# Six fused layers: weights requested a stage ahead, expert coefficients spread by DMA, key spreading and last sums moved between engines

### What is the reference?

```python
x = x + L0_xattn(layernorm(x), ctx_512)   # 16 heads of 16, causal: only 64 context rows count
x = x + L0_attn(layernorm(x))             # 16 heads, causal, with biases on q, k, v and out
x = x + L0_ffn(layernorm(x))              # quantised MLP, hidden 1024
x = x + L1_xattn(layernorm(x), ctx_512)   # 16 heads, all 1601 rows, rotary: the large attention
x = x + L1_attn(layernorm(x))             # 16 heads, causal, rotary
x = x + L1_ffn(layernorm(x))              # 16 experts, top 4, and a shared one

# L1_ffn
shared = silu_and_mul(x @ shared_gate_up_w.T) @ shared_down_w.T * sigmoid(x @ sgate_w.T)
routing = softmax(x @ gate_w.T);  topk_w, topk_ids = top_k(routing, 4)
for e in range(16):
    coef = sum(where(topk_ids == e, topk_w, 0), axis=-1)
    acc += (silu_and_mul(x @ w13[e].T) @ w2[e].T) * coef[:, None]
```

### Which lines change?

- The weights of each small attention and of the quantised MLP are requested a block earlier, into buffers that exist by then; engines wait for them where they first use them. `x` comes in two transfers, four tiles first. The quantised MLP's work buffers and four of the large attention's probability buffers reuse its raw weights' space.
- Second attention: ScalarE keeps the keys with two activations, and GpSimd spreads them over four heads with one multiplication by the head mask.
- Large attention: the passes with cosine and sine run in even batches only, two batches' worth in each; the sum and low-part passes sit at other key tiles; in the last batch VectorE adds the exponentials.
- Experts: the 17 coefficient rows are transposed, kept, written to DRAM, and from there read by DMA into each chunk's 128 partitions through five buffers. The share product, the ownership matrix and the split into three bf16 parts are gone. silu times up comes first, the coefficient's multiplication after it; the down product lags by 4 chunks, not 2.

```diff
 def small_attention
+            def spread_k(r, g):
+                pool.wait_ge(s_kT, r * SLOTS + g + 1)
+                pool.tensor_tensor(kbd[g][:, :, :, :], kT[g][:, :, :].unsqueeze(2).broadcast_to([P, DC, 4, P]),
+                                   head4[:, :].unsqueeze(1).unsqueeze(3).broadcast_to([P, DC, 4, P]), ALU.mult)\
+                    .then_inc(s_kbd, 1)
             if kind == "bias":
-                pool.wait_ge(s_boc, 1)
+                staggered(pool, ((root, 0), (root, 1), (add_bias, 0), (add_bias, 1), (root, 2), (spread_k, 0), (spread_k, 1)),
+                          ((root, 3), (add_bias, 2), (spread_k, 2)))
+                return
...
-            pe.wait_ge(s_zero, SLOTS * (nth + 1))
+            if kind != "bias":
+                pe.wait_ge(s_zero, SLOTS * (nth + 1))
+            pe.wait_ge(*loaded)
...
+                    if not is_first(r):
+                        act.wait_ge(s_kbd, upto(r - 1, g))
                     for c in range(DC):
-                        for i in range(4):
-                            last = act.activation(kbd[g][:, c, i, :], front[g][:, D + c * P:D + (c + 1) * P],
-                                                  ACT.Identity, bias=bk4[:, c, i:i + 1], scale=head4[:, i:i + 1])
+                        last = act.activation(kT[g][:, c, :], front[g][:, D + c * P:D + (c + 1) * P],
+                                              ACT.Identity, bias=w["bk"][:, c:c + 1])
+                    last.then_inc(s_kT, 1)
 def context_attention
-    SUM_AT = 3
-    KH_AT = 5
-    KL_AT = 6
+    SUM_AT = (4, 3)
+    EARLY_ROTATE_AT = (2, 3)
+    KH_AT = (6, 5)
+    KL_AT = (7, 6)
...
                 for kt in range(1, NKT):
-                    add(n, kt)
+                    if next:
+                        add(pool, n, kt)
                     if kt == NORM_AT and far and e == 1:
                         root(t + 2)
-                    if kt in (NORM_AT - 1, NORM_AT + 1) and far:
+                    if kt in EARLY_ROTATE_AT and more and e == 0:
+                        rotate(n + 2, EARLY_ROTATE_AT.index(kt))
+                    if kt in (NORM_AT - 1, NORM_AT + 1) and far and e == 0:
                         rotate(n + 3, kt // NORM_AT)
...
+                    if kt > 0 and not next:
+                        add(dve, n, kt)
 def experts_mlp
+            def write_coefficients(g):
+                sp.wait_ge(s_cTc, g + 1)
+                if g > 1:
+                    sp.wait_ge(s_hid, chunk(g - 1, 0))
+                sp.dma_start(kept[g % 2, :, :], coefT[:, :]).then_inc(s_write, 16)
+                sp.wait_ge(s_write, 16 * (g + 1))
+
+            def spread_coefficients(g, k):
+                n = chunk(g, k)
+                if n >= SHARES:
+                    sp.wait_ge(s_hid, n - SHARES + 1)
+                for e, row, end in owners(k):
+                    sp.dma_start(share[n % SHARES][row:end, :],
+                                 kept[g % 2, e:e + 1, :].broadcast_to([end - row, GW])).then_inc(s_share[n % SHARES], 16)
...
-                pe.matmul(share[:, :], ownerb[:, k, :], coefT[g % 2][:, :], start=True, stop=True).then_inc(s_share, 1)
...
-            def gated_product(g, k):
+            def pass_gate(g, k):
                 n = chunk(g, k)
                 dve.wait_ge(s_silu, n + 1)
-                dve.wait_ge(s_share, n + 1)
...
+                dve.tensor_tensor(passed[n % PASSED][:, :], silu[n % RING][:, :], up[n % 2][:, :], ALU.mult)\
+                    .then_inc(s_pass, 1)
+
+            def hidden(n):
+                dve.wait_ge(s_share[n % SHARES], arrivals(n))
+                dve.wait_ge(s_pass, n + 1)
+                if n >= HIDDEN:
+                    dve.wait_ge(s_down, n - HIDDEN + 1)
+                dve.tensor_tensor(hidT[n % HIDDEN][:, :], passed[n % PASSED][:, :], share[n % SHARES][:, :], ALU.mult)\
                     .then_inc(s_hid, 1)
...
-                    gated_product(g, k)
-                    hidden(g, k)
+                    pass_gate(g, k)
+                    if chunk(g, k) >= BEHIND:
+                        hidden(chunk(g, k) - BEHIND)
 def perceiver
-                w, pairs = attention_weights(sb, a, phase, kind)
-                load(nc, sem(f"s_{phase}_loaded"), pairs)
-                steps = small_attention(nc, sb, pb, sem, kind, phase, w, x_all, const, nth, steps)
+                steps = small_attention(nc, sb, pb, sem, "context", "a0", w0, x_all, const, 0, steps,
+                                        (s_a0, 16 * len(pairs0)))
+            with ExitStack() as stack:
+                sb, pb = holder(stack)
+                steps = small_attention(nc, sb, pb, sem, "bias", "a1", w1, x_all, const, 1, steps,
+                                        (s_a1, 16 * len(pairs1)), f0_pairs)
```

More of the change, by code:

```diff
@@ L133, in small_attention @@
         added = sb(f"{name}_added", [P, D])
-        bk4 = sb(f"{name}_bk4", [P, DC, 4])
+        kT = [sb(f"{name}_kT{g}", [P, DC, P]) for g in G]
     if kind == "rope":
@@ L181, in small_attention, with _ @@
     with nc.Block() as block:
+        @block.sync
+        def _(sp):
+            for dst, src, arrived in later:
+                sp.dma_start(dst, src).then_inc(arrived, 16)
         @block.gpsimd
@@ L197, in _ @@
                             .then_inc(s_ctx, 1)
[L198 to L204, removed]
+                    root(r, g)
         @block.tensor
@@ L214, in turn_x @@
                 if not is_first(r):
-                    pe.wait_ge(s_kbd, upto(r - 1, g))
+                    if kind == "bias":
+                        pe.wait_ge(s_kT, r * SLOTS + g - 1)
+                    else:
+                        pe.wait_ge(s_kbd, upto(r - 1, g))
                 for c in range(DC):
@@ L380, in keep_probT @@
                 act.copy(probT[g][:, 4:8, :], score[g][:, 1, :]).then_inc(s_pTc, 1)
+            if kind == "bias":
+                act.wait_ge(*loaded)
             if kind == "rope":
@@ L395, in _, with make_bias @@
                 dve.sem_inc(s_x, LEAD)
-            if kind == "bias":
-                dve.tensor_tensor(bk4[:, :, :], w["bk"][:, :].unsqueeze(2).broadcast_to([P, DC, 4]),
-                                  head4[:, :].unsqueeze(1).broadcast_to([P, DC, 4]), ALU.mult)
+            def make_bias(r, g):
+                dve.wait_ge(*loaded)
                 dve.wait_ge(s_bo, 1)
@@ L418, in turn @@
             def turn(r, g):
+                if is_first(r) and g == 0:
+                    dve.wait_ge(*loaded)
                 dve.wait_ge(s_qk, LEAD + upto(r, g))
@@ L457, in _ @@
                           ((shift, 1), (normalise, 4), (scale_heads, 0), (turn, 3), (gather, 5), (update_x, 0)),
+                          start)
+            elif kind == "bias":
+                staggered(dve, ((gather, 0), (gather, 1), (make_bias, 0), (normalise, 0), (normalise, 1), (gather, 2),
+                                (normalise, 2), (shift, 0), (gather, 3)),
+                          ((shift, 1), (normalise, 3), (scale_heads, 0), (gather, 4), (update_x, 0)),
                           start)
@@ L562, in context_attention @@
     RING = 4
-    prob = [sb(f"cx_prob{i}", [P, 2, QW]) for i in range(RING + 1)]
+    prob = [place.rearrange("p (u q) -> p u q", u=2) for place in room] + [sb("cx_prob4", [P, 2, QW])]
     acc = sb("cx_acc", [P, 2, QW])
@@ L663, in is_first, with add @@
         return isinstance(n, int) and n == 0
+    def add(engine, n, kt):
+        rows = slice(0, nk(kt))
+        engine.wait_ge(s_exp, n * 2 * NKT + 2 * kt + 2)
+        if kt == 1:
+            engine.wait_ge(s_sum, n)
+        else:
+            engine.wait_ge(s_acc, n * NSUM + kt - 1)
+        sofar = prob[0][rows, :, :] if kt == 1 else acc[rows, :, :]
+        engine.tensor_tensor(acc[rows, :, :], sofar, prob[slot(kt)][rows, :, :], ALU.add).then_inc(s_acc, 1)
     with nc.Block() as block:
@@ L1071, in batch @@
                         keep_kv(n + 1, 1 - e)
-                    if kt == KH_AT and more:
+                    if kt == KH_AT[e] and more:
                         keep_kh(n + 2)
@@ L1369, in quantised_mlp @@
     y1T = [sb(f"f0_y1T{g}", [P, DC, P], BF16) for g in G]
-    hid = [sb(f"f0_hid{g}", [P, FF]) for g in G]
-    scaled = [sb(f"f0_scaled{g}", [P, FF]) for g in G]
+    hid = [w1[:, 4 * g:4 * g + 4, :].rearrange("p i d -> p (i d)") for g in G]
+    scaled = [w2[:, g, :] for g in G]
     y2 = [sb(f"f0_y2{g}", [P, FF], BF16) for g in G]
@@ L1617 @@
 CE = E + 1
-PARTS = 3
 def experts_weights(sb, a):
@@ L1630, in experts_weights, with owners, experts_mlp @@
     pairs += [(wd[:, 7 * i:7 * i + 7, :], a["moe_wd"][:, 7 * i:7 * i + 7, :]) for i in range(NFC // 7)]
-    pairs += [(owner[:, :, :], a["moe_owner"])]
-    return (wgu, wd, wr, before, owner), pairs
-def experts_mlp(nc, sb, pb, sem, x_all, const, out, wgu, wd, wr, before, owner):
+    return (wgu, wd, wr, before), pairs
+def owners(k):
+    row, found = 0, []
+    while row < P:
+        e = min((k * P + row) // FE, E)
```

(106 more changed lines are left out.)

108 lines of the change are left out of this document (42 added, 66 removed).

### What does the profiler show before the change?

One profiled execution on the slowest core, in us unless ns is written; L12 is line 12 of the kernel. 1 busy time (PEld: TensorE's weight loads), 2 busy tenths in 40 slices (PEclk: granted clock), 3 DMA queues, 4 the chain that ended last, 5 costly groups with the idle time before them and its releaser, 6 DMA issues. The chain is left out here.

```text
span 2930.7 us, 46798 instructions
## 1 busy us (share of the span) xinstructions
PE 2696.7 (92%) x16937; PEld 1667.6 (57%) x16984; DVE 1573.9 (54%) x2432; ACT 1145.1 (39%) x2192; POOL 1243.2 (42%) x664
## 2 busy tenths in 40 slices
PE   6969568899999999999999999999869899999999
PEld 4646346556655665566566656655436455655555
DVE  4747575565566557556655665575359533332322
ACT  3647553354445434543544454445335211111110
POOL 1011013586677668767766776687600000000000
PEclk9979787999999999999999999999989899999999
DMA  1000400110111111110111110111040000000000
GB/s 47 0 17 0 155 1 24 58 58 29 45 40 52 34 34 51 45 40 28 57 37 37 40 57 28 45 40 34 1 199 0 1 1 8 1 8 0 1 8 7
DMA packets 27084, 100.34 MB, mean 34 GB/s; under 512 B 3904, under 2 KB 8640, under 8 KB 25216
## 3 DMA queue, kind: packets, MB, share of 16 engines
q1 hardware_dynamic: 25632, 97.60, 10.0%
q10 hardware_dynamic: 1376, 1.71, 0.2%
HBM read 57.68 MB, written 2.10 MB: 20 GB/s over the span
## 5 line engine op out<-in xcount | busy, mean ns | idle before, releaser
L736 POOL TENSOR_TENSOR cx_acc<-cx_acc,cx_prob 128x1024 f32<-128x1024 f32 (+1 forms) x352 | 836.0, 2375 | 329.2 <-ACT cx_prob L1029 315.1
L1029 ACT ACTIVATE cx_prob<-cx_st 128x512 f32<-128x512 f32 (+1 forms) x832 | 473.0, 595 | 485.9 <-PE cx_st L870 430.5
L1133 DVE TENSOR_REDUCE cx_mhalf<-cx_mx 128x1 f32<-128x804 f32 x512 | 480.6, 988 | 169.8 <-PE cx_mx L846 169.8
L881 PE MATMUL cx_av<-cx_prob,cx_kv 128*64 128x512 f32 (+1 forms) x1664 | 445.6, 614 | 0.0
L869 PE MATMUL cx_st<-cx_q,cx_k 128*128 128x512 f32 (+1 forms) x832 | 367.0, 441 | 4.2 <-ACT cx_prob L1029 3.5
L870 PE MATMUL cx_st<-cx_q,cx_k 128*128 128x512 f32 (+1 forms) x832 | 328.6, 395 | 0.0
L846 PE MATMUL cx_mx<-cx_kp,cx_q 128*128 128x402 f32 x1024 | 296.6, 376 | 19.5 <-DVE cx_mhalf L1133 18.4
L846 PEld LDWEIGHTS cx_mx<-cx_kp,cx_q 128*128 128x128 f32 x1024 | 167.4, 188 | 200.1 <-DVE cx_mhalf L1133 182.5
L1859 ACT ACTIVATE moe_silu<-moe_gate 128x512 f32<-128x512 f32 x112 | 66.9, 598 | 522.6 <-PE moe_gate L1767 522.6
L1945 DVE TENSOR_TENSOR moe_gated<-moe_silu,moe_share 128x512 f32<-128x512 f32 x112 | 77.0, 687 | 331.5 <-ACT moe_silu L1859 329.8
L869 PEld LDWEIGHTS cx_st<-cx_q,cx_k 128*128 128x128 f32 (+1 forms) x832 | 154.8, 186 | 169.7 <-ACT cx_prob L1029 127.7
(11 more groups left out here) (217 smaller groups left out, 3728.2 us busy)
## 6 DMA issues: line engine op xcount, KB each, us to landing
cx_k<-cx_kp SPq DMA_DIRECT2D x32, 804.0 KB, 3.9
cx_ctx<-in_cx_ctxN SPq DMA_DIRECT2D x32, 416.0 KB, 3.3
cx_ctxr<-in_cx_ctxrN SPq DMA_DIRECT2D x32, 416.0 KB, 3.9
cx_k<-cx_kp SPq DMA_DIRECT2D x32, 402.0 KB, 5.2
moe_wgu<-in_moe_wgu SPq DMA_DIRECT2D x7, 1024.0 KB, 12.9
moe_wd<-in_moe_wd SPq DMA_DIRECT2D x4, 896.0 KB, 24.3
x_all<-in_x SPq DMA_DIRECT2D x1, 2048.0 KB, 6.3
f_w<-in_f_w SPq DMA_DIRECT2D x2, 1024.0 KB, 5.9
```

Of the source, the lines that this page charges most:

```text
L736: pool.tensor_tensor(acc[rows, :, :], sofar, prob[slot(kt)][rows, :, :], ALU.add).then_inc(s_acc, 1)
L881: last = pe.matmul(av[DCX * p:DCX * p + DCX, :], kv[e][0:nk(kt), kt, :], prob[slot(kt)][0:nk(kt), p, :], start=(kt == 0), stop=(kt == NKT ...
L1029: act.activation(prob[slot(kt)][rows, p, :], st[p][rows, :], ACT.Exp).then_inc(s_exp, 1)
L1133: dve.tensor_reduce(mhalf[:, i // 2, i % 2:i % 2 + 1], mx[i % 2][:, :, 0:KQ], AX.XY, ALU.max)\
```

### What were the times without the change?

| what | value |
|---|---|
| measured time, median of 3 | 2929.6 us (2922.28 to 2931.96) |
| profiled execution's own time | 2932.56 us |
| its span | 2930.7 us |
| PE (TensorE) busy | 2696.7 us, 92% |
| DVE (VectorE) busy | 1573.9 us, 54% |
| ACT (ScalarE) busy | 1145.1 us, 39% |
| POOL (GpSimd) busy | 1243.2 us, 42% |
| GpSimd's additions of 128x1024 in the large attention | 836.0 us in 352, mean 2375 ns |
| loads of 256 KB of `o` weights, issue to landing | 3.6 us |
| mean granted TensorE clock | 0.964 |

### Did it help?

Change in run time: -2.9%.

The changed kernel took 2845.88 us in the median of four runs (2837.08 to 2848.17), the kernel before 2930.78 us (2922.28 to 2935.04): a ratio of 0.9708, 95% interval 0.9678 to 0.9738, or 85 us less.

The account below looks back on a forecast made before the run. TensorE was taken to set the end almost everywhere: 2929.6 - 30 (stage changes) - 24 (experts) - 20 (large attention) + 3 (second attention) = 2858.6 us, and a few us of clock made it 2854, between 2832 and 2880.

Parts of the forecast that it names:

- Experts 24 us: Experts: 112 chunks each lose the share product's 0.2 us, 22 us, and the first share's casts and waits perhaps 2.
- the way to a slower kernel that was feared: Experts: 256 KB spread transfers take 7.2 us without overlapping and set the pace; kernel about 3085 us; slower: chance 0.03.
- Large attention 20 us: Large attention: two passes less per odd batch free 15 us of 17; VectorE's faster additions take 5 from the last wait.
- Stage changes 30 us: Start and stage gaps: weights loaded a stage ahead and x in two parts take off 7, 8, 4 and 11 us.
- The reason given for the largest gap: Gap before the third attention: VectorE stood idle 12.75 us for that attention's weights; 11 us to be taken off.
- Second attention 3 us lost: Second attention's key spreading: two activations plus a 2.38 us GpSimd pass replace eight, 2.91 us; 0.2 us more a tile.
- A few us from the clock: After idle stretches: shorter ones spare a few us of low TensorE clock, taking the forecast from 2858.6 to 2854 us.

Follow-up runs that it names:

- the variant with later requests: Changed kernel with the third attention's five weights requested in the quantised MLP's main block instead of its preparation block: 2834.19 us, one run.

### Why was the prediction right, and where a step was not?

The kernel went from 2930.8 to 2845.9 us because of three things of about the same size, each of which took work or idle time from TensorE, the engine that sets the end. By the two traces, whose spans differ by 95.5 us:

- **Experts, 28 us.** Each of 112 chunks lost one bf16 product, the one that spread the coefficients over the partitions and that DMA now stands in for, on an engine without idle time: 5.37 us a chunk before, 5.16 after. With a product of that size put back, and all else as changed, the stage took 23.8 us more and the kernel 2869.4 us. The other 4 us are read from the traces alone; 3 of them lie at the stage's start: no wait for the first share (1.9 us), and the second product of the first chunk at the faster pace (1.88 us where it took 3.14).
- **Large attention, 28 us.** GpSimd had 37.4 us of additions and turning passes in each odd batch of 40 us, so its sums came late to TensorE: the product that reads them started 2.2 to 2.4 us after the one before it, and 0.9 in the changed kernel. With two turning passes moved from there to the even batches, odd ones took 38.82 us instead of 40.37 in the median (40.12 to 40.40), and even ones the same 60.0. With the passes put back in every batch the odd ones took 40.15 us and the stage 18.7 us more. With the last batch's sums back on GpSimd, TensorE waited 5.9 us for them and the stage took 6.7 us more.
- **Stage changes, 26 us net.** With the weights requested a stage ahead and x in two parts, gaps and start gave 5.1, 8.7, 4.3 and 12.4 us, and the quantised MLP's preparation took 4.5 of them back. With the second and third attentions' and the MLP's weights again requested just ahead of use, the gaps were 6.3, 4.9 and 11.6 us, and the kernel took 2858.6 us, 13 us more.

The rest is 6 us in the second attention and 7 us in stages whose code did not change. The traces show a larger gain than the 85 us of the medians, as the traced execution of the changed kernel was its fastest; so the gain forecast, 76 us, was 9 us short by the medians and 20 by the traces to which the terms below are compared.

The steps of the prediction, one by one:

- *Experts 24 us*, from 0.2 us a chunk for the dropped product and 2 for the start: right in its mechanism; measured 28. The transfers of the coefficients took 3.0 us for 256 KB with 26 us to come in, and TensorE never waited for them, so the way to a slower kernel that was feared, transfers of 7.2 us one after another, did not happen.
- *Large attention 20 us*, 15 from odd batches and 5 from the end: the mechanism was right, the size too small. The forecast took TensorE's idle time before the product on the sums, some 1.1 to 1.2 us a pair of batches; the odd batch lost 1.5. Of that 1.4 is how much earlier this product starts: where its sums are there, it starts 0.17 us before the listed end of the one before it (0.91 us after that one's start, which lasts 1.08), and the idle time leaves that out. What the last 0.1 us is stays open; ScalarE's waits for GpSimd are not it, as they were 48.6 us before and 47.9 after. The end gave 8 us: 7.9 in the last interval between scaled heads and 1.4 behind it, less 1.2 in the interval before. The wait was 6 of them; the product after it took 1.08 us where it had taken 1.97.
- *Stage changes 30 us*: gaps and start gave 30.5, but the sum had no term for what requests made a stage earlier cost there, and that step failed. Five requests more stood in the list of the MLP's preparation behind those of the large attention's weights; one alone took SyncE 10.3 us to issue and the last 5.7, and the block's barrier waits for SyncE too. VectorE stood idle 5.6 us there. With the five requested in the next block, that idle time was 0.6 us and the preparation 4.9 us shorter. The start shows the same in small: forecast 7 us, measured 5.1; without the second attention's weights in the first block's list the first attention began 3.1 us earlier still. The reason given for the largest gap, 12.75 us "for the third attention's weights", was wrong too: it ended with SyncE's last request for the experts' weights, at 2138.96 us before the first operation at 2139.46, while the attention's own weights had landed within 6 us of their request, by 2133.5 us. With both lists again ahead of a barrier the gap was 11.6 us, and the stage began 0.49 us after the end of the last request for the experts' weights. So what closed it, by these times, is that those requests no longer stand ahead of a barrier; they were not moved by themselves.
- *Second attention 3 us lost*: the one term with the wrong sign. The stage after its start became 5.9 us shorter, and the period of a tile went from 8.64 to 8.33 us. The path was told rightly: scores, maximum, exp, keys. The size was that of another operation: GpSimd's pass over 128x1024 was taken at the 2.38 us of an addition of two full operands, and the multiplication of keys read four times over by a mask of four columns took 1.90. So two activations, 0.63 us, and the pass came to 2.6 us against 2.91. With the eight activations put back the period was 8.64 us again.
- *A few us from the clock*, spared by shorter idle stretches: in stages left alone the traces differ by 7 us in favour of the changed kernel, 4.5 of it in the quantised MLP. There the mean granted clock in the two stretches of 20 us from 69 us after the stage's start was 0.70 and 0.56 of full speed before, 0.94 and 0.74 after. That it came from shorter gaps is not shown: the same code took 133.7 us in the changed kernel and 136.8 in the variant with later requests, and the first attention 142.3 us and, with the keys on ScalarE, 136.8.

### What carries over to other kernels?

A load requested early costs the engine that requests it: if much is requested ahead of it, and a barrier follows in the same block, the barrier waits for the request and not only for the data, so long lists belong into blocks without a barrier close behind. Idle time before a late operation can be less than what its lateness costs: products that follow one another directly overlap a little. In a loop bound by one engine, look for the iteration in which a helper engine is full, and move the helper's work to the longer one. Price an operation from a row of the same operand shapes: GpSimd's pass over 128x1024 with both operands broadcast from smaller ones took 1.90 us where two full ones took 2.38. That it was the operands and not the multiplication is borne out by its multiplications of two full 128x832, 1.97 us, as long as its additions of that size.

### What did the runs show of the hardware?

- Issuing a DMA took SyncE 0.33 to 0.6 us mostly, but 10.29, 2.20 and 5.65 us for three weights of 256 KB behind some 9 MB of others, and 4.65 us for one behind some 3 MB at the start. The same three took 0.42, 0.43 and 1.82 us when requested 13 us later. The Trainium skill, "DMA: Bandwidth & Descriptors", section "Issuing engines are not separate DMA queues", says that issuing from several engines only saves the sequencer's own time for issuing, usually little beside the transfer. Here that time was the whole cost: 4.9 us at a barrier.
- 17 coefficient rows read back from memory into 128 partitions, 112 times, raised the bytes read from 57.68 to 85.20 MB and cost TensorE nothing; the requests of 32 to 256 KB landed in 2.4 to 3.0 us.
- In the large attention VectorE's normalisation of 128x256 took 2.43 to 2.46 us in 14 of 16 cases, before and after, and 0.41 us in the first two, ahead of GpSimd's additions, and in the small attentions. At 631.62 us of the kernel before it took 2.45 us, and ended 0.15 us after a GpSimd addition of 2.37 us that had begun 0.07 us before it. This agrees with the Trainium skill, "SBUF — State Buffer", section "SBUF: two separate sides": VectorE, in its faster modes or with two inputs in SBUF, and GpSimd share a pair of ports that the one that starts first holds for its whole instruction, while the other is blocked. Which of the page's conditions this operation meets is not shown here.
- A stage of the same code differs by 3 to 7 us between executions: the first attention took 136.8 to 143.8 us in the eight traces. Between 142.3 and 136.8 us the difference lies ahead of the first update of x, in the pace of TensorE's products: eight of 128x128 took 2.07 us at 20.7 us in the changed kernel, and 1.16 at 18.9 with the keys on ScalarE. The granted clock was 1.00 in both for the first 18 us of the stage, and 0.91 against 1.00 in the next 19 to 20, so it does not show the slower pace of those first products. Single totals don't resolve changes of that size; the stage that was touched does.
